# Rebuilding the part of an attention and mixture kernel that runs up to the first scores: statistics, low-rank product, router and constants

### What does this kernel compute?

```python
def reference(x, Wq, bq, Wk, bk, Wv, bv, base_W, router_W, lora_A, lora_B):
    # x: (4, 2048, 4096) f32; 32 query heads of 128, 16 key/value heads
    xn = (x - mean(x)) / sqrt(var(x) + 1e-5)             # over the 4096 columns
    q, k, v = xn @ Wq.T + bq, xn @ Wk.T + bk, xn @ Wv.T + bv
    w = softmax(causal(q k^T / sqrt(32)))                # two query heads per k/v head
    s = w v
    base = xn @ base_W.T
    top 2 of softmax(xn @ router_W.T), renormalised -> w_dense    # 8 experts
    mid = (xn @ lora_A[e]) * w_dense                     # 8 experts x rank 16 = 128 columns
    ffn = base + 2 * (mid @ lora_B)
    return x + s * silu(ffn)
```

### Which lines change?

The matrix of ones becomes 32 columns wide and is set by VectorE instead of loaded. Each group of four chunks of x (and of squares) is summed into four separate groups of 32 partitions of one PSUM bank, and a product with a constant fp32 matrix then adds the four parts and scales them (`means`). Statistics of the next block are issued in eighths between the pieces of K and V. The low-rank weights get a place of their own (the halves of `kT[1]` and `vt[1]`, not yet in use), and each block's low-rank product follows its second Q. The router's logits and their transposes move behind the last K and V. The constants that are still loaded are waited for later, the second block of x is loaded ahead of the Q weights, the ring loses the low-rank weights' place, and the presets of the output wait for the first base weights instead of for x, with one semaphore per head.

```diff
-        ones = en(nc.sbuf_tensor("ones", [128, 128], BF16))
+        ones = en(nc.sbuf_tensor("ones", [128, 32], BF16))
+        mean = en(nc.sbuf_tensor("mean", [128, 128], F32))
...
+        p32 = [gt[:, 512:1024], gt[:, 1024:1536]]
+        lA = [kT[1], vt[1]]
...
+        sums, sqs = S[:, 1024:1536], S[:, 1536:2048]
...
             def v_round(i, ts):
+                if i == 0 and ts == 0:
+                    E.wait_ge(sem["const_in"], 16 * 6)
...
-            def statistics(ts, q):
-                sums, sqs = S[:, 1024 * (ts % 2):1024 * (ts % 2) + 512], S[:, 1024 * (ts % 2) + 512:1024 * (ts % 2) + 1024]
-                if ts >= 2 and q == 0:
-                    E.wait_ge(sem["ln_row"], 6 * (ts - 1))
-                E.wait_ge(sem["xin%d" % (4 * ts + q)], 16)
-                for ch in range(8 * q, 8 * q + 8):
-                    nc.tensor.matmul(sums, ones[:, :], xn[:, ts, ch, :], start=(ch == 0), stop=(ch == NCH - 1))
-                for h in range(2):
-                    n = 8 * ts + 2 * q + h
-                    E.wait_ge(sem["sq_done"], n + 1)
-                    for c in range(4):
-                        ch = 8 * q + 4 * h + c
-                        m = nc.tensor.matmul(sqs, ones[:, :], sqb[n % 2][:, c, :], start=(ch == 0), stop=(ch == NCH - 1))
-                    m.then_inc(sem["sq_used"], 1)
-            E.wait_ge(sem["const_in"], 16 * 7)
-            for q in range(4):
-                statistics(0, q)
+            def statistics(ts, e):
+                n = 8 * ts + e
+                if ts > 0 and e == 0:
+                    E.wait_ge(sem["ln_row"], 6 * (ts - 1) + 3)
+                E.wait_ge(sem["xin%d" % (4 * ts + e // 2)], 16)
+                for c in range(4):
+                    nc.tensor.matmul(sums[32 * c:32 * c + 32, :], ones[:, :], xn[:, ts, 4 * e + c, :],
+                                     start=(e == 0), stop=(e == 7))
+                E.wait_ge(sem["sq_done"], n + 1)
+                for c in range(4):
+                    m = nc.tensor.matmul(sqs[32 * c:32 * c + 32, :], ones[:, :], sqb[n % 2][:, c, :],
+                                         start=(e == 0), stop=(e == 7))
+                m.then_inc(sem["sq_used"], 1)
+            def means(ts):
+                E.wait_ge(sem["p32_v"], ts + 1)
+                E.wait_ge(sem["p32_s"], ts + 1)
+                nc.tensor.matmul(sums, mean[:, :], p32[0], start=True, stop=True)
+                nc.tensor.matmul(sqs, mean[:, :], p32[1], start=True, stop=True).then_inc(sem["mean_mm"], 1)
+            def low_rank(ts):
+                if ts == 2:
+                    E.wait_ge(sem["ln_row"], 6 * 3 + 3)
+                for ch in range(NCH):
+                    if ts == 0 and ch % 16 == 0:
+                        E.wait_ge(sem["la_in%d" % (ch // 16)], 16)
+                    w = lA[ch // 16][:, 128 * (ch % 16):128 * (ch % 16) + 128]
+                    m = nc.tensor.matmul(S[:, block(ts)], w, xn[:, ts, ch, :], start=(ch == 0), stop=(ch == NCH - 1))
+                m.then_inc(sem["mid_mm"], 1)
+            E.wait_ge(sem["konst_set"], 3)
+            for e in range(8):
+                statistics(0, e)
+            means(0)
             for ts in range(4):
-                if ts == 3:
-                    E.wait_ge(sem["cast_in"], 16)
-                    for ch in range(NCH):
-                        if ch % 4 == 0:
-                            E.wait_ge(sem["xn_op"], 48 + 2 * (ch // 4) + 2)
-                        for t4 in range(4):
-                            m = nc.tensor.matmul(Ob[32 * t4:32 * t4 + 8, :], rt[:, 8 * ch:8 * ch + 8], xn[:, t4, ch, :],
-                                                 start=(ch == 0), stop=(ch == NCH - 1))
-                    m.then_inc(sem["lg_mm"], 1)
-                for q, tile in enumerate([("K", 0, ts), ("V", 0, ts), ("Q", 0, ts, 0), ("Q", 0, ts, 1)]):
-                    if tile == ("Q", 0, ts, 1):
-                        v_round(0, ts)
-                    if ts < 3:
-                        statistics(ts + 1, q)
+                for n, tile in enumerate([("K", 0, ts), ("V", 0, ts)]):
                     for k in range(4):
                         proj_piece(tile, k)
+                        if ts < 3:
+                            statistics(ts + 1, 4 * n + k)
                     if tile == ("K", 0, 3):
-                        E.wait_ge(sem["lg_ev"], 4)
-                        E.wait_ge(sem["t_ev"], ROUND[("RT",)])
-                        for tc in range(16):
-                            m = nc.tensor.transpose(Tb[:, 8 * tc:8 * tc + 8], lgT[:, 128 * tc:128 * tc + 128], idf[:, :])
+                        E.wait_ge(sem["cast_in"], 16)
+                        for ch in range(NCH):
+                            for t4 in range(4):
+                                m = nc.tensor.matmul(Ob[32 * t4:32 * t4 + 8, :], rt[:, 8 * ch:8 * ch + 8], xn[:, t4, ch, :],
+                                                     start=(ch == 0), stop=(ch == NCH - 1))
+                        m.then_inc(sem["lg_mm"], 1)
+                if ts == 3:
+                    E.wait_ge(sem["lg_ev"], 4)
+                    E.wait_ge(sem["t_ev"], ROUND[("RT",)])
+                    for tc in range(16):
+                        m = nc.tensor.transpose(Tb[:, 8 * tc:8 * tc + 8], lgT[:, 128 * tc:128 * tc + 128], idf[:, :])
+                    m.then_inc(sem["t_mm"], 1)
+                for k in range(4):
+                    proj_piece(("Q", 0, ts, 0), k)
+                    if k == 0 and ts < 3:
+                        means(ts + 1)
+                v_round(0, ts)
+                for k in range(4):
+                    proj_piece(("Q", 0, ts, 1), k)
+                if ts == 3:
+                    for r in range(2):
+                        E.wait_ge(sem["gate_v"], 10)
+                        E.wait_ge(sem["t_ev"], ROUND[("WT", r)])
+                        for b in range(8):
+                            tc = 8 * r + b
+                            m = nc.tensor.transpose(Tb16[:, 128 * b:128 * b + 128], wrep[:, 128 * tc:128 * tc + 128], idb[:, :])
                         m.then_inc(sem["t_mm"], 1)
-            for r in range(2):
-                E.wait_ge(sem["gate_v"], 10)
-                E.wait_ge(sem["t_ev"], ROUND[("WT", r)])
-                for b in range(8):
-                    tc = 8 * r + b
-                    m = nc.tensor.transpose(Tb16[:, 128 * b:128 * b + 128], wrep[:, 128 * tc:128 * tc + 128], idb[:, :])
-                m.then_inc(sem["t_mm"], 1)
-            E.wait_ge(sem["wr_in0"], 32)
-            for ts in range(4):
-                for ch in range(NCH):
-                    m = nc.tensor.matmul(S[:, block(ts)], wr[0][:, 128 * ch:128 * ch + 128], xn[:, ts, ch, :],
-                                         start=(ch == 0), stop=(ch == NCH - 1))
-                m.then_inc(sem["mid_mm"], 1)
+                low_rank(ts)
...
             nc.vector.memset(konst[:, :], EPS).then_inc(sem["konst_set"], 1)
-            E.wait_ge(sem["const_in"], 16 * 7)
-            nc.vector.tensor_scalar(bq[:, :], bq[:, :], SCALE, None, ALU.mult).then_inc(sem["konst_set"], 1)
-            nc.vector.tensor_scalar(bv[:, :], bv[:, :], 0.5, None, ALU.mult).then_inc(sem["konst_set"], 1)
+            nc.vector.memset(ones[:, :], 1.0).then_inc(sem["konst_set"], 1)
+            nc.vector.memset(mean[:, :], 1.0 / (32 * C)).then_inc(sem["konst_set"], 1)
             for ts in range(4):
-                sums, sqs = S[:, 1024 * (ts % 2):1024 * (ts % 2) + 512], S[:, 1024 * (ts % 2) + 512:1024 * (ts % 2) + 1024]
                 r0 = 6 * ts
-                if ts > 0:
-                    v_evict(0, ts - 1)
                 E.wait_ge(sem["sq_used"], 8 * ts + 8)
-                nc.vector.tensor_scalar(m32, sums, 1.0 / C, None, ALU.mult).then_inc(sem["ln_row"], 1)
+                nc.vector.tensor_copy(p32[0], sums).then_inc(sem["p32_v"], 1)
+                E.wait_ge(sem["mean_mm"], ts + 1)
+                nc.vector.tensor_copy(m32, sums).then_inc(sem["ln_row"], 1)
                 E.wait_ge(sem["ln_row"], r0 + 1)
                 nc.vector.tensor_mul(v32, m32, m32).then_inc(sem["ln_row"], 1)
                 E.wait_ge(sem["ln_row"], r0 + 2)
-                nc.vector.scalar_tensor_tensor(v32, sqs, 1.0 / C, v32, ALU.mult, ALU.subtract).then_inc(sem["ln_row"], 1)
+                nc.vector.tensor_sub(v32, sqs, v32).then_inc(sem["ln_row"], 1)
...
+                    if ts == 0 and q == 0:
+                        E.wait_ge(sem["const_in"], 16 * 6)
+                        nc.vector.tensor_scalar(bq[:, :], bq[:, :], SCALE, None, ALU.mult).then_inc(sem["konst_set"], 1)
+                        nc.vector.tensor_scalar(bv[:, :], bv[:, :], 0.5, None, ALU.mult).then_inc(sem["konst_set"], 1)
+                    if ts > 0 and q == 0:
+                        v_evict(0, ts - 1)
...
-            def squares(ts, q):
-                for n in range(8 * ts + 2 * q, 8 * ts + 2 * q + 2):
```

(85 more changed lines are left out.)

### Where does the old version spend its time?

The page is one execution under the profiler, slowest core; times in us unless marked ns, Lnnn a source line. Parts: engine busy times, 40 slices in busy tenths (PEclk is TensorE's granted clock), DMA queues, the critical chain, the costliest instruction groups (busy, mean ns, idle before and its releaser), DMA issues.

```text
span 2016.4 us, 37274 instructions; the slowest of 8 cores (2012.4 to 2016.4 us)
## 1 busy us (share of the span) xinstructions
PE 1862.9 (92%) x14240; PEld 1179.4 (58%) x14240; DVE 804.6 (40%) x1425; ACT 546.2 (27%) x940; POOL 149.8 (7%) x206
## 2 busy tenths in 40 slices
PE   3788899999999999999999999999999999999775
PEld 1233346665666666665766566666666566665654
DVE  0444512345333443345234433344234533344554
ACT  3333102222222322233222322223222222232332
POOL 2000000000000000010000100000000000000100
PEclk9889899999999999999999999999999999999998
DMA  9999641213311322023211332142121332130111
GB/s 155 172 178 167 104 79 18 32 30 52 54 32 30 54 51 32 12 49 51 38 33 30 52 53 32 13 72 47 18 33 30 52 54 33 30 54 12 17 14 11
DMA packets 30521, 104.81 MB, mean 52 GB/s; under 512 B 4240, under 2 KB 21776, under 8 KB 21776
## 3 DMA queue, kind: packets, MB, share of 16 engines
q0 software_dynamic: 29088, 85.54, 26.7%
q1 hardware_dynamic: 1264, 16.89, 4.9%
HBM read 154.39 MB, written 33.55 MB: 93 GB/s over the span
## 4 chain that ended last, share of the span: by engine, by line
PE 84%; DVE 7%; ACT 4%; issue 3%; DMA 1%; DVEq 0%; ACTq 0%; SPq 0%; POOL 0%; POOLq 0%
PE pj L228 40%; PE pj L241 21%; PE Tb L343 6%; PE S L333 6%; PE Ob L353 5%; ACT pp L534 3%; DVE xn L391 2%; DVE xn L389 2%; DMA bv<-bvi 1%; PE S L309 1%; PE S L264 1%; PE S L270 1%; DVE negm L436 1%; PE pj L247 1%; PE S L334 1%
## 5 line engine op out<-in xcount | busy, mean ns | idle before, releaser
L228 PE MATMUL pj<-xn,wr 128*128 128x512 bf16 x3840 | 902.2, 381 | 11.9 <-DVE xn L391 11.8
L228 PEld LDWEIGHTS pj<-xn,wr 128*128 128x128 bf16 x3840 | 359.1, 98 | 387.1 <-issue 24.3
L241 PE MATMUL pj<-wfs,xn 128*128 128x256 bf16 x4096 | 484.6, 273 | 0.0
L241 PEld LDWEIGHTS pj<-wfs,xn 128*128 128x128 bf16 x4096 | 391.4, 98 | 51.1 <-issue 0.2
L534 ACT ACTIVATE pp<-S,negm 128x128 bf16<-128x128 f32 (+15 forms) x256 | 298.7, 1167 | 277.6 <-DVE negm L436 222.0
L436 DVE TENSOR_REDUCE negm<-S 128x1 f32<-128x128 f32 (+15 forms) x256 | 328.5, 1283 | 6.0 <-PE S L334 3.3
L444 DVE COPY pp<-Tb 128x1024 bf16<-128x1024 bf16 (+7 forms) x384 | 204.7, 533 | 278.5 <-PE Tb L343 277.0
L343 PE MATMUL Tb<-idb,pp 128*128 128x128 bf16 x2176 | 183.8, 219 | 49.1 <-ACT pp L534 29.1
L343 PEld LDWEIGHTS Tb<-idb,pp 128*128 128x128 bf16 x2176 | 146.0, 97 | 121.8 <-issue 80.7
L607 POOL DMA_DIRECT2D out<-gt x128 | 109.1, 852 | 1331.3 <-DVE gt L463 1305.0
L545 ACT ACTIVATE th<-pj 128x256 f32<-128x256 f32 x128 | 49.2, 384 | 572.4 <-PE pj L247 572.4
(11 more groups left out here) (65 smaller groups left out, 639.6 us busy)
## 6 DMA issues: line engine op xcount, KB each, us to landing
wr<-wkqv POOLq DMA_DIRECT2D x31, 1024.0 KB, 9.0
xn<-xb POOLq DMA_DIRECT2D x16, 1024.0 KB, 76.1
wfs<-wf POOLq DMA_DIRECT2D x16, 1024.0 KB, 12.7
out<-gt POOLq DMA_DIRECT2D x128, 128.0 KB, 3.1
wfs<-wkqv POOLq DMA_DIRECT2D x2, 1024.0 KB, 48.1
lB<-lBi POOLq DMA_DIRECT2D x8, 64.0 KB, 15.4
out<-xsel SPq DMA_DIRECT2D x8, 55.2
rt<-rti POOLq DMA_DIRECT2D x1, 64.0 KB, 50.7
```

The lines of the kernel that those rows point to most:

```text
L228: m = nc.tensor.matmul(dst[:, :], w[:, 128 * ch:128 * ch + 128], xn[:, ts, ch, :], start=(ch == 0), stop=(ch == NCH - 1))
L241: nc.tensor.matmul(dst, xn[:, m // 4, ch, 128 * (m % 4):128 * (m % 4) + 128], wfs[:, 256 * ch:256 * ch + 256], start=(ch == 0), stop=False)
```

### How fast was the old version?

| what (profile before) | value |
|---|---|
| span of the slowest core; all cores | 2016.4 us; 2012.4 to 2016.4 us |
| mean granted TensorE clock | 0.986 |
| PE / PEld / DVE / ACT / POOL busy | 92% / 58% / 40% / 27% / 7% |
| chain that ended last, by engine | PE 84%, DVE 7%, ACT 4%, issue 3%, DMA 1% |
| first statistics matmul | 33.40 us |
| last of block 0's statistics ends; normalising of block 0 begins | 51.15 us; 56.83 us |
| last normalising operation of blocks 0, 1, 2, 3 ends | 76.65, 130.75, 183.32, 235.2 us |
| first scores | 296.57 us |
| DMA, moved in the first four of 40 slices | 155, 172, 178, 167 GB/s |
| landing after issue: lB; base weights (median) | 15.4 us; 12.7 us |

### Did it help?

Change in run time: -0.69%.

The changed kernel took 2003.68 us (median of 4 runs, 2000.55 to 2004.07) against 2016.92 us (4 runs, 2016.42 to 2017.22) on the same chip: ratio 0.9931, 95% interval 0.9914 to 0.9948. It is faster by 13.2 us, where 61 were forecast, and lies outside the forecast range.

What follows compares the result with a forecast made beforehand. Up to 296 us a chain through three engines, not one, was taken to bound the kernel. Gains of 12.5, 37.5 and 17 us, less some 4.5, sum to 62.5; with 2 kept back, 1956 us, range 1945 to 1971.

Steps and rivals of the forecast that it cites:

- presets move beside attention, which has DMA to spare: Output presets, moved to run during attention: claimed to find spare DMA there; no time was charged for it.
- Constants not waited for: First block's start: without the wait for constants, block 0 is normalised from about 44 us instead of 56.8, 12.5 us gained.
- Blocks 1 to 3: Next three blocks, with statistics ending after K and V: 121 us instead of 158.6, 37.5 us gained.
- nearly a tie: Per-block limit in the next three blocks: chain 39.5 us, TensorE about 41 us, so both nearly equal.
- From the last normalising operation to the first scores: Stretch of 61 us behind the last normalisation: low-rank product three quarters forward (-21), K overlapping (-5), router (+9); 17 gained.
- the exposed router: Router behind the last normalisation: no longer covered by other work, costing 9 us.
- The row of sixteen: Sixteen router matmuls in separate column groups took 1.51 us, so quartered statistics cost TensorE about 5 us per block, not 14.
- First base weights waited for: After the last Q: first base weights and lB, landing 15.4 us after issue without cover, are waited for some 4.5 us.
- The forecast's way to slower: Statistics on TensorE: column groups run one after another at 0.45 us, periods about 67 us, about 2034 us; slower given 0.025.

### Why was the prediction wrong by 48 us?

**Main cause.** The change earned nearly what was forecast and gave most of it back in its least regarded part, the move of the eight output presets (copies of x into the output, to which the results are then added) from behind the loads of x to behind the first base weights. There the eight copies of 2 MB run in a row for some 108 us (238 to 346) just when attention sends its first results. Four results of 128 KB landed after 50 to 80 us instead of 3, the six output slots filled, and ScalarE, which writes the gates (the factors of the results) into these slots, waited 52.4 us for two of them. TensorE, which needs what VectorE and ScalarE make behind the gate, stopped with it twice: 17.2 and 27.5 us of the chain. With this part alone in the old kernel the time rose by 44 us, from 2017.3 to 2061.0; with the whole change but one preset per head it fell to 1960.7.

**The step that failed: "presets move beside attention, which has DMA to spare".** It was priced at nothing. What speaks for it on the page is the mean DMA share of that stage, 0 to 0.4 in the slices from 300 us on. The mean says that the bytes find room in 1,700 us; it does not say what a transfer meets that comes while 16.8 MB stand in the other queue. Nor did the forecast ask how late a result may be. Gates are written ahead of results, so the slot of the first result, issued at 257.3 us, was wanted again at 290.2, only 33 us later, and the first four results took 50 to 80.

**What makes a result so late.** Presets go through SyncE's queue and results through GpSimd's; the page counts both on the same 16 DMA engines. The presets' queue moved long packets, by size in the trace 256 of 64 KB (median 6.2 us each) and 128 of 4 bytes, which the page's counts make a mean of 43.7 KB; a result is 128 rows of 1 KB. From 265 to 344 us, with work in both queues, 290 packets of the presets and 291 of GpSimd's queue were served, one for one. The Trainium skill, in DMA: Bandwidth & Descriptors, section Queues, rings and completion order, says that each DMA engine goes round the queues and drains a whole packet of one before it turns to the next. The trace agrees, with 290 to 291. So the first result's rows, moving from 265.6 us on, were not done before 305.1. The second stood behind it in the same queue and landed 38 us after it; the third and fourth came within 2 us of the second, when the presets had ended. With the same bytes in 4 KB pieces the DMA engines stayed full and the turns were about the same (254 packets of GpSimd's queue to 286 of the presets from 284 to 294 us), but results landed in 15 to 26 us and the kernel took 1959.5 to 1965.8 us. So it is not the load of the engines that makes a result late but the length of the packet that each of its rows waits for. The pieces were also issued more slowly, and that share was not measured by itself.

**Undoing the move would not have saved the forecast either.** With the presets put back behind x the rebuilt kernel took 1993.2 us: the faster start asks for its first base weights at 226 us, while presets still run, and they landed after 41.4 and 47.6 us instead of the 9.6 and 15.9 of the changed kernel; TensorE waited 35.1 us. The two queues took turns there too, 111 packets to 111 from 212 to 247 us. In the kernel before, the presets (issued from 129.9 to 134.3 us, landing at most 96.7 us later) ended ahead of the next load at 244.4 us. The old kernel's slow start had hidden them.

**The terms that held.**

- Constants not waited for: normalising of the first block from 46.9 us; 44 forecast, 56.8 before. 9.9 us gained for 12.5.
- Blocks 1 to 3: last normalising operations end 40.6, 41.7 and 41.7 us apart (124 in all, 121 forecast, 158.6 before): 34.6 gained for 37.5. TensorE is the limit here: from 67.0 to 165.0 us the chain is TensorE alone, with five products and the statistics without a gap. The forecast had about 41 us a block for TensorE beside 39.5 for the chain through VectorE, called it nearly a tie and added up the smaller. The eight matmuls of one statistics step took 0.33 + 0.22 us, so 4.4 us a block; 5 forecast.
- From the last normalising operation to the first scores: 40.3 us instead of 61.4; 21 gained for 17. Most of the difference is the exposed router: its 128 matmuls took 7.0 us where the old kernel had 1.5 at this place, so 5.5 net, where 9 were charged. The row of sixteen that the forecast read (1.51 us) ran at a granted clock of 0.67, these at 1.00.
- First base weights waited for: 5.1 us, 4.5 forecast.

Together 65.4 - 5.1 = 60.3 us up to and including the first base weights, 62.5 forecast. Of that the two stops take 44.6, which leaves 15.7; the spans differ by 14.2. The 1.5 us between them is not worked out; the slow clock behind the stops is of that size. After TensorE had stood for 15 us, eight projection matmuls took 3.41 us instead of 1.73, the lower of its two levels (1.2 instead of 2.4 GHz): the granted clock was 0.50 from 310 to 314 us.

With the stops gone the forecast's other terms are enough: with one preset per head the kernel took 1960.7 us, 5 us above the forecast and inside its range.

**The other side.** The forecast's way to slower was that the four column groups of 32 run one after another. They ran together: 128 router matmuls of 512 columns in 7.01 us are 0.055 us each, against 0.216 for a projection matmul (6.91 us for 32), a factor of 3.9. The Trainium skill, in TensorEngine Tiling (Array Packing), section Theoretical Speedup, gives up to four times for a dimension of 32 or less, and the trace agrees. The danger lay in a transfer, not in a matmul.

### What carries over to other kernels?

When a change moves a long copy, list what else has transfers in flight during its whole length, and ask of each how late it may come; a low mean DMA share answers neither. Look at the length of the copy's packets as well as at its bytes. A long contiguous copy can be dealt out, one piece per stage where it is needed: 1960.7 us here against 2003.7 with all eight in a row. A stage that is made faster also asks for its next data earlier, and may run into a transfer that used to be over by then.

### What did the runs show of the hardware?

- A 2 MB copy from memory to memory took 9.5 us with no other copy beside it; eight of them in a row took about 108 us, and made a 1 MB load on the other queue take 41 to 48 us instead of 10 to 16, and a 128 KB result 50 to 80 instead of 3.
- Two queues with work took turns packet by packet at three pairs of lengths: 290 to 291 with 64 KB against 1 KB, 111 to 111 with 64 KB against mostly 8 KB, 286 to 254 with 4 KB against 1 KB.
- Full DMA engines did not by themselves make results that late: with 4 KB pieces and a DMA share of about 1, they landed in 15 to 26 us instead of 50 to 80.
- Each of the two fp32 matmuls of 512 columns that add the four partial sums took 0.86 us (two instructions each in the trace), four times the 0.216 us of a bf16 one.
